# Pairs of rows summed by accumulating DMAs ahead of the matmuls that take them

## The edit

For 24 of the 32 values of r, in all four column groups, the tiles of taps 0 and 1 are no longer summed apart by TensorE. Both halves of such a pair are written at one shape (2 x 27 x 28) into buffers of their own, five steps ahead of the step that takes the sum; an accumulating DMA, issued by GpSimd, adds the second half onto the first; TensorE then takes the sum as one tile. That makes 96 sums, spread between steps 10 and 253, and 264 steps where there were 288. There are four slots of pairs. Tap 0 is computed one column wider (28 for 27) than before, and the border terms (`pads`) are changed to match. To make room, one copy of the weights is dropped and the operands of the convolutions share memory with the pairs: their clearing by GpSimd and the last step of the weights' quantisation move behind the last sum.

```diff
+TAP_A, TAP_B = 0, 1
+SUMMED = 24
+SUMS = 4
+AHEAD = 5
+FIRST_SUM = 10
...
+WIDER = ((1, HW), (0, HW))
+PAIR = 2 * HW * (HW - 1)
...
+    steps = 9 * 32 - SUMMED
+    groups = []
+    for g in range(4):
+        at = {FIRST_SUM + int((r + g / 4) * (steps - FIRST_SUM - 8) / SUMMED): r for r in range(SUMMED)}
+        assert len(at) == SUMMED
+        single = iter([(t, r) for t in range(TAPS) for r in range(32) if r >= SUMMED or t not in (TAP_A, TAP_B)])
+        groups.append([("sum", None, at[s]) if s in at else ("single",) + next(single) for s in range(steps)])
+    sums = [(s, g, groups[g][s][2]) for s in range(steps) for g in range(4) if groups[g][s][0] == "sum"]
+    tiles, parts = [], []
     spent = dict(vec=0.0, act=0.0)
-    steps = []
-    for s in range(TAPS * 32):
+
+    def assign(where):
+        e = "vec" if spent["vec"] + VEC_COST(where) <= spent["act"] + ACT_COST(where) else "act"
+        spent[e] += VEC_COST(where) if e == "vec" else ACT_COST(where)
+        return e
+
+    for s in range(steps):
         spent["vec"] += EXTRA_VEC.get(s, 0); spent["act"] += EXTRA_ACT.get(s, 0)
-        tap, r = divmod(s, 32)
-        step = []
-        for g in range(4):
-            e = "vec" if spent["vec"] + VEC_COST(inside(tap)) <= spent["act"] + ACT_COST(inside(tap)) else "act"
-            spent[e] += VEC_COST(inside(tap)) if e == "vec" else ACT_COST(inside(tap))
-            step.append((tap, r, e))
-        steps.append(step)
-    return steps
+        tiles.append([groups[g][s] + (None if groups[g][s][0] == "sum" else assign(inside(groups[g][s][1])),) for g in range(4)])
+        parts.append([(n, part, tap, 4 * r + g, assign(WIDER)) for n, (at, g, r) in enumerate(sums) if at - AHEAD == s for part, tap in enumerate((TAP_A, TAP_B))])
+    return tiles, parts, sums
...
-        w0 = sb("w0", [128, TAPS, 128]); w0_neg = sb("w0_neg", [128, TAPS, 128])
+        w0_neg = sb("w0_neg", [128, TAPS, 128])
...
-        wq1 = sb("wq1", [128, TAPS, 128]); wq1r = sb("wq1r", [128, TAPS, 128], F32R); wq2 = sb("wq2", [128, TAPS, 128]); wq2b = sb("wq2b", [128, TAPS, 128], BF16)
+        wq1 = sb("wq1", [128, TAPS, 128]); wq2 = sb("wq2", [128, TAPS, 128])
...
-        x_hi = sb("x_hi", [128, 2, PW, PW], F32R); x_lo = sb("x_lo", [128, 2, PW, PW], F32R); xq = sb("xq", [128, 2, PW, PW], BF16)
...
+        last = sb("pair_last", [128, PAIR])
+        with nc.sbuf_tensor("c_pair", [128, 2 * SUMS - 2, PAIR], F32) as pair:
+            parts = [[pair[:, 2 * k], pair[:, 2 * k + 1]] for k in range(SUMS - 1)] + [[sh.proj[:, :, :].rearrange("p a b -> p (a b)")[:, 0:PAIR], last[:, :]]]
+        x_hi = sb("x_hi", [128, 2, PW, PW], F32R); x_lo = sb("x_lo", [128, 2, PW, PW], F32R); xq = sb("xq", [128, 2, PW, PW], BF16)
+        wq1r = sb("wq1r", [128, TAPS, 128], F32R); wq2b = sb("wq2b", [128, TAPS, 128], BF16)
+        assert 2 * 2 * PW * PW + PW * PW + TAPS * (128 + 64) <= (2 * SUMS - 2) * PAIR
...
-            pool.memset(x_hi[:, :, :, :].bitcast(F32), 0.0).then_inc(s_pool, 1)
-            pool.memset(x_lo[:, :, :, :].bitcast(F32), 0.0).then_inc(s_pool, 1)
-            pool.memset(xq[:, :, :, :], 0.0).then_inc(s_pool, 1)
...
+            reduced = False
+            for n, (at, g, r) in enumerate(SUM_AT):
+                if not reduced and at - AHEAD > AT_W["max"] + 4:
+                    pool.wait_ge(s_vs, 2)
+                    pool.partition_all_reduce(wmax_all[:, :], wmax[:, :], 128, RMAX).then_inc(s_mxa, 1)
+                    reduced = True
+                wait(pool, s_tv, VEC_SUM[n])
+                wait(pool, s_ta, ACT_SUM[n])
+                pool.dma_start(out=parts[n % SUMS][0], in_=parts[n % SUMS][1], accum_op=ALU.add).then_inc(s_summed[n % SUMS], 16)
+
+            pool.wait_ge(s_free, SUM_AT[-1][0] + 1)
+            pool.memset(x_hi[:, :, :, :].bitcast(F32), 0.0).then_inc(s_pool, 1)
+            pool.memset(x_lo[:, :, :, :].bitcast(F32), 0.0).then_inc(s_pool, 1)
+            pool.memset(xq[:, :, :, :], 0.0).then_inc(s_pool, 1)
+            pool.memset(sh.proj[:, :, T:TP], 0.0).then_inc(s_pool, 1)
...
+                        for n, (at, _, _) in enumerate(SUM_AT):
+                            if at == s: pe.wait_ge(s_summed[n % SUMS], 16 * (n // SUMS + 1))
...
+                                kind, tap, r, _ = step[g]
+                                (y0, y1), (x0, x1) = WIDER if kind == "sum" else inside(tap)
+                                tile = parts[SUM_AT.index((s, g, r)) % SUMS][0] if kind == "sum" else ring[:, s % RING, g, :]
...
+                    if c == 0: act.wait_ge(s_pool, POOL_ALL)
...
+                        for n, part, tap, f, e in PARTS[s]:
+                            if e == "act":
+                                if n >= SUMS: act.wait_ge(s_free, SUM_AT[n - SUMS][0] + 1)
+                                act.activation(packed(parts[n % SUMS][part], WIDER), window(xn, tap, WIDER), ACT.Relu, bias=w0_neg[:, tap, f:f + 1]).then_inc(s_ta, 1)
...
+                yield AT_W["final"]
+                dve.wait_ge(s_free, SUM_AT[-1][0] + 1)
+                k.sync()
+                k.do(dve.tensor_scalar(wq1r[:, :, :], wq1[:, :, :], LEVELS, None, ALU.subtract))
+                dve.tensor_scalar(wq2b[:, :, :], wq2[:, :, :], LEVELS, None, ALU.subtract).then_inc(s_wready, 1)
...
-                                dve.tensor_scalar(packed(ring[:, s % RING, g, :], inside(tap)), window(xn, tap, inside(tap)), w0[:, tap, 4 * r + g:4 * r + g + 1], 0.0, ALU.subtract, ALU.max).then_inc(s_tv, 1)
+                                dve.tensor_scalar(packed(ring[:, s % RING, g, :], inside(tap)), window(xn, tap, inside(tap)), w0_neg[:, tap, 4 * r + g:4 * r + g + 1], 0.0, ALU.add, ALU.max).then_inc(s_tv, 1)
+                        for n, part, tap, f, e in PARTS[s]:
+                            if e == "vec":
+                                if n >= SUMS: dve.wait_ge(s_free, SUM_AT[n - SUMS][0] + 1)
+                                dve.tensor_scalar(packed(parts[n % SUMS][part], WIDER), window(xn, tap, WIDER), w0_neg[:, tap, f:f + 1], 0.0, ALU.add, ALU.max).then_inc(s_tv, 1)
```

More of the change, by code:

```diff
@@ L1 @@
 from contextlib import ExitStack
-from itertools import accumulate
 import numpy as np
@@ L71, with counts @@
 AT_GN = dict(stats=60, aggr=65, mean=72, dev=78, devs=86, var=92, std=96, xn=104, shift=110)
-AT_W = dict(tanh=20, sums=4, shift=8, border=12, max=24, scale=32, quant=36, bn_std=38, bn=54, logits=12, coef=58, constants=70, mixu=80)
+AT_W = dict(tanh=20, sums=4, shift=8, border=12, max=24, scale=32, quant=36, bn_std=38, bn=54, logits=12, coef=58, constants=70, mixu=80, final=9 * 32 - SUMMED - 3)
 NK = 16
-POOL_FIRST = 7; POOL_ALL = 10
+POOL_FIRST = 7; POOL_ALL = 11
 AT_BOX = [130, 134, 138, 142]; AT_BOX_SUM = 150
-EXTRA_VEC = {AT_W["sums"]: 4.0, AT_W["border"]: 2.0, AT_W["shift"]: 1.1, AT_W["max"]: 1.3, AT_W["max"] + 2: 1.3, AT_W["scale"]: 0.5, **{AT_W["quant"] + 2 * i: 0.7 for i in range(8)}, AT_W["bn"]: 0.6, AT_W["logits"]: 0.4, AT_W["coef"]: 2.0, AT_W["constants"]: 1.5, AT_W["mixu"]: 0.4, **{AT_W["mixu"] + 4 * i: 0.5 for i in range(1, 4)}, **{s: 1.9 for s in AT_BOX}}
+EXTRA_VEC = {AT_W["sums"]: 4.0, AT_W["border"]: 2.0, AT_W["shift"]: 1.1, AT_W["max"]: 1.3, AT_W["max"] + 2: 1.3, AT_W["scale"]: 0.5, **{AT_W["quant"] + 8 * q + 2 * i: 0.7 for q in range(2) for i in range(3)}, AT_W["final"]: 1.5, AT_W["bn"]: 0.6, AT_W["logits"]: 0.4, AT_W["coef"]: 2.0, AT_W["constants"]: 1.5, AT_W["mixu"]: 0.4, **{AT_W["mixu"] + 4 * i: 0.5 for i in range(1, 4)}, **{s: 1.9 for s in AT_BOX}}
 EXTRA_ACT = {AT_W["tanh"]: 4.4, AT_W["bn_std"]: 2.0}
-DISTANCE = distance_steps()
+DISTANCE, PARTS, SUM_AT = distance_steps()
 NSTEP = len(DISTANCE)
-VEC_UP = list(accumulate(sum(e == "vec" for _, _, e in step) for step in DISTANCE))
-ACT_UP = list(accumulate(sum(e == "act" for _, _, e in step) for step in DISTANCE))
+def counts(engine):
+    tiles, sums, n = [], {}, 0
+    for step, parts in zip(DISTANCE, PARTS):
+        n += sum(e == engine for _, _, _, e in step)
+        tiles.append(n)
+        for k, _, _, _, e in parts:
+            n += e == engine
+            sums[k] = n
+    return tiles, sums
+VEC_UP, VEC_SUM = counts("vec")
+ACT_UP, ACT_SUM = counts("act")
 class Shared:
@@ L132, in conv_layers @@
         s_gdev = sem("group_dev_ready"); s_gvar = sem("group_var_ready"); s_gstd = sem("group_std_ready"); s_xn = sem("xn_ready")
-        s_pool = sem("pool_chain"); s_tv = sem("tiles_vec"); s_ta = sem("tiles_act"); s_free = sem("ring_free"); s_xs = sem("x_shifted"); s_border = sem("border_done"); s_box = sem("box_ready")
+        s_summed = [sem(f"summed{i}") for i in range(SUMS)]; s_pool = sem("pool_chain"); s_tv = sem("tiles_vec"); s_ta = sem("tiles_act"); s_free = sem("ring_free"); s_xs = sem("x_shifted"); s_border = sem("border_done"); s_box = sem("box_ready")
         s_acc = sem("distance_ready"); s_x1 = sem("x1_ready"); s_v = sem("vec_chain")
@@ L166, in _ @@
```

(51 more changed lines are left out.)

## The program it belongs to

```
P, ho, wo = _patches(x)                 # 3x3 windows, padded by 1: K = 128*9 values each
Wc = W.reshape(F, -1)                   # F = 128 filters
def chunk_fn(wc):
    return jnp.sum(jnp.abs(wc[None, :, :, None] - P[:, None, :, :]), axis=2)
neg_l1 = -jax.lax.map(chunk_fn, Wch)
out = neg_l2 + jax.lax.stop_gradient(neg_l1 - neg_l2)
...
x = x + _L0_conv_ref(_gn(x), L0_conv_W)
x = _L1_conv_ref(x, ...)                # two quantised 3x3 convolutions
...                                     # two layers on tokens follow
```

## The kernel as it stood

| | |
|---|---|
| time before, median of 3 runs | 1776.39 us |
| profiled execution, its own time | 1776.66 us |
| span of the core shown | 1774.9 us |
| TensorE matmul busy | 1514.3 us (85%) |
| VectorE busy | 1389.0 us (78%) |
| ScalarE busy | 1373.1 us (77%) |
| GpSimd busy | 132.4 us (7%) |
| first and last distance matmul start | 19.7 and 739.9 us |
| first read of the finished accumulator | 747.63 us |

### Profiler output for the unedited kernel

The page is one execution under the profiler, slowest core; times in us unless marked ns, Lnnn a source line. Parts: engine busy times, 40 slices in busy tenths (PEclk is TensorE's granted clock), DMA queues, the critical chain, the costliest instruction groups (busy, mean ns, idle before and its releaser), DMA issues. The chain is left out here.

```text
span 1774.9 us, 37790 instructions; the slowest of 8 cores (1766.4 to 1774.9 us)
## 1 busy us (share of the span) xinstructions
PE 1514.3 (85%) x16404; PEld 827.0 (47%) x16404; DVE 1389.0 (78%) x2557; ACT 1373.1 (77%) x1107; POOL 132.4 (7%) x140
## 2 busy tenths in 40 slices
PE   5999999999999999945666665767786999986999
PEld 2444433334455555521132222334353678865888
DVE  7999999998989989739999998978858963453111
ACT  7999999998999999709979988999998962220223
POOL 2000000000000000010000000000002433310111
PEclk9999999999999999968989988898888999997999
DMA  4000000000000000000011110010110222421335
GB/s 110 2 1 2 1 2 1 2 2 1 2 2 2 1 2 2 1 24 25 24 33 41 32 42 25 25 48 25 37 35 22 54 69 67 122 80 35 109 116 149
DMA packets 71333, 60.96 MB, mean 34 GB/s; under 512 B 6648, under 2 KB 65920, under 8 KB 71168
## 3 DMA queue, kind: packets, MB, share of 16 engines
q1 hardware_dynamic: 71168, 58.54, 11.7%
HBM read 49.33 MB, written 9.19 MB: 33 GB/s over the span
## 5 line engine op out<-in xcount | busy, mean ns | idle before, releaser
L276 PE MATMUL c_acc<-c_ring,c_onehot 128*32 128x351 f32 (+3 forms) x9216 | 727.5, 478 | 6.4 <-DVE c_ring L532 6.4
L329 ACT ACTIVATE c_ring<-c_xn,c_w_neg 128x1458 f32<-128x1458 f32 (+2 forms) x451 | 672.3, 1566 | 49.2 <-PE c_acc L276 46.1
L532 DVE TENSOR_SCALAR c_ring<-c_xn,c_w 128x1512 f32<-128x1512 f32 (+2 forms) x701 | 648.6, 995 | 48.0 <-PE c_acc L276 47.4
L276 PEld LDWEIGHTS c_acc<-c_ring,c_onehot 128*32 128x32 f32 x9216 | 324.7, 110 | 408.4 <-issue 328.7
L1223 ACT ACTIVATE t_ring<-t_ring 128x3136 f32<-128x3136 f32 (+40 forms) x270 | 481.5, 1832 | 37.7 <-DVE t_ring L1518 35.3
L1518 DVE TENSOR_SCALAR t_ring<-proj 128x300 f32<-128x300 f32 (+55 forms) x1091 | 432.0, 470 | 31.9 <-PE t_psS L1123 23.3
L1123 PE MATMUL t_psS<-t_ring,vhot 128*32 128x144 f32 (+36 forms) x4608 | 340.9, 437 | 124.2 <-ACT t_ring L1223 92.5
L1123 PEld LDWEIGHTS t_psS<-t_ring,vhot 128*32 128x32 f32 x4608 | 129.4, 119 | 335.1 <-issue 157.7
L1206 ACT ACTIVATE t_filter_work<-t_psC,sg 128x392 f32<-128x392 f32 x128 | 75.1, 588 | 175.1 <-PE t_psC L1078 174.9
L1078 PE MATMUL t_psC<-t_toep_lo,t_U_hi 128*128 128x392 f32 (+3 forms) x384 | 125.5, 327 | 0.9 <-ACT t_filter_work L1206 0.9
L1078 PE MATMUL t_psC<-t_toep_hi,t_U_lo 128*128 128x392 f32 (+3 forms) x384 | 117.9, 308 | 0.0
(11 more groups left out here) (243 smaller groups left out, 706.9 us busy)
## 6 DMA issues: line engine op xcount, KB each, us to landing
t_filter_work<-in_toep_dram SPq DMA_DIRECT2D x32, 393.0 KB, 3.4
t_filter_work<-mix_scratch SPq DMA_DIRECT2D x64, 192.0 KB, 2.6
mix_scratch<-t_filter_work SPq DMA_DIRECT2D x32, 256.0 KB, 2.8
t_filter_work<-in_toep_dram SPq DMA_DIRECT2D x32, 197.0 KB, 3.0
t_filter_work<-in_mp_dram SPq DMA_DIRECT2D x16, 256.0 KB, 3.7
t_filter_work<-in_mm_dram SPq DMA_DIRECT2D x16, 256.0 KB, 3.9
t_filter_work<-mix_scratch SPq DMA_DIRECT2D x64, 64.0 KB, 1.8
c_xin<-in_x_dram SPq DMA_DIRECT2D x1, 784.0 KB, 7.4
```

What stands on the lines that cost most here:

```text
L276: mm = pe.matmul(plane(acc[32 * g:32 * g + 32, ch, 0:HALF])[:, top - ROWS * h:end - ROWS * h, x0:x1], onehot[:, 31 - r:63 - r], ring[:, s ...
L329: act.activation(packed(ring[:, s % RING, g, :], inside(tap)), window(xn, tap, inside(tap)), ACT.Relu, bias=w0_neg[:, tap, 4 * r + g:4 * r ...
L532: dve.tensor_scalar(packed(ring[:, s % RING, g, :], inside(tap)), window(xn, tap, inside(tap)), w0[:, tap, 4 * r + g:4 * r + g + 1], 0.0, ...
```

## Forecast, written ahead of the run

TensorE was taken to bound the distance stage, with the tile writers becoming the limit after the change: of some 45 us they could give back, 8 to 10 are lost, so 1776 - 36 = 1740 us, range 1718 to 1780.

## Timing with the edit

New time over old: 1.0226, so slower.

With the change the kernel takes 1816.25 us, median of 4 runs, for 1776.37 us before in the same session: the ratio is 1.0226, 95% interval 1.0206 to 1.0246. It is slower by 40 us, where 36 us less were forecast.

A forecast was written before the change was run, and what follows sets the result against it.

The forecast's parts named there:

- TensorE loses 24 steps: Distance stage: 24 steps at 2.53 us leave TensorE, about 61 us less a few; its floor falls to about 670 us.
- The writers of tiles become the limit: Distance stage: VectorE and ScalarE give back only idle time, about 47 us each less 2; 8 to 10 us lost.
- The sums land in time: Pair transfers: a sum due every 6.6 us has about 13 us from writers to matmul; a few us of waits.
- the load of x: Transfer of about a sum's size, landed 7.4 us after issue among others; taken as guide for the sums' landing.
- a lead of 13 us: Five steps, about 13 us, that each sum has from its writers to its matmul.
- GpSimd was idle through the stage: Issue of the sums in the distance stage: GpSimd is idle there, so issuing costs it nothing.
- 0.3 us for each sum: Possible disturbance between issue and VectorE, shown by no row: over 96 sums it would take 29 us of the gain.
- Slower, if each sum takes 10 us and they pass one at a time: Accumulates read two sources: 96 sums last 960 us, not 680; kernel near 2020 us; slower by over 2% given 0.15.

## Afterwards

### Why the prediction was wrong

The forecast was 1740 us, 36 us less than before; the kernel took 1816.3 us, 40 us more. The first two steps below held; the third, that the sums land in time, failed.

*TensorE loses 24 steps, some 61 us less a few.* Right, if a little high. When plain copies issued by SyncE stood in the place of the sums, and TensorE waited for none of them, it was busy 676.4 us up to the first read of the accumulator, for 729.7 us before: 53 us less.

*The writers of tiles become the limit, and give back only their idle time, about 45 us, of which some 10 are lost.* Right in mechanism, and the loss too high: next to nothing of the 45 us was lost. In that run, with the copies from SyncE, the stage ended 46.8 us earlier, VectorE was the busiest engine (680.0 of 700.8 us) and waited 6.8 us for TensorE for 47.4 before, and the kernel took 1730.3 us, near the 1740 forecast. This is about what the change would bring if its transfers came in time and disturbed nobody; no run had true sums and no pauses, so it is an estimate.

*The sums land in time, with a few us of waits.* This is the step that failed. TensorE waited 74.4 us for them. The forecast took the time of a transfer from the load of x, 7.4 us from issue to landing, held it against a lead of 13 us and found it short enough; the medians after, 8.4 and 8.9 us, bear that out. But the load was issued by SyncE and the sums are issued by GpSimd, and there the issue itself was held up: one that takes 0.86 us undisturbed took up to 20.4 us.

*GpSimd was idle through the stage, so issuing costs it nothing; if it and VectorE disturb each other, 0.3 us for each sum would take 29 us.* The possibility was seen, left out of the sum, and priced in the wrong form. VectorE lost nothing to the issues (a tile took 1007 ns with them on GpSimd and 1009 ns with them on SyncE). GpSimd lost, and not a little each time, but much now and then: eight issues of 13.8 to 20.4 us are behind all of the 74.4 us. An idle engine is not one that can work whenever it likes.

*Slower, if each sum takes 10 us and they pass one at a time.* Slower it was, but not for this. With plain copies from GpSimd in the place of the sums, the transfers landed after 5.0 us (median) for 8.4, and the kernel still took 1805.7 us.

**The main cause.** An issue on GpSimd can be held up for as long as VectorE writes its tiles in the fast form (1.5 elements a nanosecond) without a pause. The delay feeds itself: as the sum isn't issued, TensorE stands still; VectorE, with up to four steps of ring ahead of it, writes on and holds the issue up until the ring is full; only then does the issue end, 0.1 us after VectorE's last tile, and TensorE still has to wait for the landing, with the ring full and both writers idle. Seven of TensorE's eight waits for sums came about like this; behind the eighth, of 3.0 us, the issue of 13.8 us ended while VectorE wrote on. The same copies took 1805.7 us issued by GpSimd and 1730.3 us issued by SyncE: 75 us lie in who issues them. With true sums from GpSimd and VectorE made to stop until each is issued, the kernel took 1752.5 us for the 1816.3 of the change alone, and no issue over 2.66 us; with VectorE fully busy in a slower form of the tile (1.85 us for 1.0), no issue took over 1.18 us, and most ran from start to end beside one such tile.

The Trainium skill has the rule, in *SBUF — State Buffer*, section *Who interferes with whom*: VectorE in a two-port mode and GpSimd share a pair of ports that one of them holds alone, and a DMA issued by GpSimd starves for want of its descriptors. The runs agree: the issue by SyncE (1730.3 us, no wait for a transfer) and the slower form with accumulated output, which that section of the Trainium skill leaves out of the two-port forms (1.18 us at most), were both free of it. By the same section the pair is held for one instruction; here an issue was held for 19 us, across some 20 tiles, and for the size of the delay the measurement decides.

**The sum after the fact.** TensorE's work fell by 53.2 us (729.7 to 676.4, with the copies from SyncE). In the change itself it was busy 14.5 us longer than that (691.0), as its granted clock was 0.95 over the stage for 1.00: while it stood still from 214.5 to 226.5 us of the trace the clock fell from 1.00 to 0.50, that is from 2.4 to 1.2 GHz, it was still 0.50 at 226 to 228 us when the matmuls ran again, and 1.00 from 230 us on (window, length, busy us of TensorE, its weight loads, VectorE, ScalarE and GpSimd, granted clock, DMA share, GB/s):

```profile
214.50:216.00 1.50, 0.00 (x0) 0.00 (x0) 1.50 (x3) 1.50 (x2) 1.50 (x1) 1.00 0.00 0
222.00:226.50 4.50, 0.00 (x0) 0.02 (x1) 0.00 (x0) 0.00 (x0) 1.84 (x3) 0.50 1.02 195
226.00:228.00 2.00, 1.49 (x12) 0.68 (x16) 0.00 (x0) 0.00 (x0) 0.00 (x0) 0.50 1.11 224
230.00:232.00 2.00, 2.00 (x29) 0.81 (x25) 1.35 (x2) 1.36 (x1) 0.00 (x0) 1.00 1.00 203
```

In the whole stage TensorE was busy for 32.3 us at the lower clock, and for 3.4 us with the copies from SyncE; half of the difference is the 14.5 us. It stood idle 102.4 us for 17.9 before, 84.5 us more. -53.2 + 14.5 + 84.5 = +45.8 us at the end of the stage, on the slowest core; 35 to 40 us on the other seven.

### What to carry to other kernels

Ask of a DMA not only how long it flies but which engine issues it and what that engine must share: beside a VectorE that writes fast tiles back to back, a transfer issued by GpSimd landed up to 17 us later than its median here (25.6 for 8.4 us), so use another issuer where the operation allows it, or give VectorE short stops. Judge the lead of a prefetch by the longest issue, not by the median landing. And a consumer that waits doesn't free a producer with a deep ring at once; whatever is starved by that producer then waits for the ring to fill.

### What the runs showed of the hardware

- Short stops do out of proportion well: 49 waits of 17.9 us in all brought the longest issue from 20.4 to 2.66 us.
- Most issues of the changed kernel came through in about 1.5 us between back-to-back tiles, and 16 of 96 took over 5 us. Which are held isn't chance, as the same 11 sums have an issue over 5 us on all eight cores, with copies as with sums; what decides it stays open.
- In the changed kernel nearly every issue that had none queued ahead of it ended 0.13 us or less behind the end of a VectorE instruction (66 of 69); beside the slower form 84 of 96 started and ended within one tile.
- 756 KB from SBUF to SBUF landed after 3.5 us (median) as a copy issued by SyncE, after 5.0 us as a copy from GpSimd (3.5 at best), and as an accumulate from GpSimd after 5.7 us with VectorE in the slower form and 6.5 us with its pauses. The step from copy to accumulate was worth 10.6 us of time in the changed kernel.
- The hold is one-sided: VectorE's tile kept its 1.0 us in every run with the fast form.
